# NF4 weights from four two-slope activations and two clamps, in place of a slope and five bumps

### What does this kernel compute?

```python
x = layernorm(x + attn(x))                 # 16 heads, rotary, causal, 1024 wide
x = layernorm(x + fake_quant(x) @ fake_quant(ctx))
def dequant4(codes, absmax):               # codes int32 0..15, one absmax for each 64 inputs
    w = NF4[codes].reshape(o, i // 64, 64) * absmax[:, :, None]
    return w.reshape(o, i)
Wg, Wu, Wd = dequant4(g...).T, dequant4(u...).T, dequant4(d...).T    # 1024x2752, 1024x2752, 2752x1024
y1 = x @ Wg + x @ g_lora_a @ g_lora_b
y2 = x @ Wu + x @ u_lora_a @ u_lora_b
x3 = relu(y1) * y2
x = layernorm(x + x3 @ Wd + x3 @ d_lora_a @ d_lora_b)
```

### What does the change do?

- NF4(code) becomes, up to a factor UNIT that is put into other operands, `prelu(prelu(prelu(code)))` plus `prelu(clamp_a(code))` plus `clamp_b(code)` plus a constant. ScalarE runs four Prelu for a tile, VectorE one clamp and two additions, GpSimd one clamp and the multiplication by the scale.
- The rows of the weights are dealt to the partitions so that one 128x1024 (or 128x512) tile of scales serves 2 to 8 tiles of weights; 16 loads of scales replace 132.
- The work goes tile by tile, not in pairs. The projections hold 28 tiles, the attention 8, the quantized product 2, the feed-forward 28. All 22 tiles of down are stored and loaded again.
- The two head halves of Q and K lie in 64 partitions each, so the scores use 64 rows, and the masked copies of Q go; the copies that gather Q and K are twice as many and half as tall.

```diff
-SPILL = 16
+SPILL = FT
-A_DUOS = 9
-B_DUOS = 6
-X_DUOS = 1
+A_TILES = 28
+B_TILES = 8
+X_TILES = 2
-CODES = 6
-ACCS = 4
+CODES = 4
+SCALES = 3
+BUFS = 2
+STAGES = 2
+AHEAD = 3
...
+    def bend(self, act, p, j):
+        kind, scale, _, alpha = SLOPES[j]
+        slot = p % BUFS
+        src = (self.code[:, p % CODES], self.bent[:, slot], self.bent[:, slot], self.clamp_a[:, slot])[j]
+        out = (self.bent[:, slot], self.bent[:, slot], self.term_a[:], self.term_b[:])[j]
+        done = (self.first_bent, self.second_bent, self.a_ready, self.b_ready)[j]
+        self.nc.scalar.activation(out, src, ACT.Prelu, bias=self.bias[:, j:j + 1], scale=scale, alpha=alpha
+                                  ).then_inc(done, 1)
...
+        p, j = divmod(stage, STAGES)
+        if p == 0 and j == 0:
+            self.first_bend(act, 0)
+            self.second_bend(act, 0)
+        if j == 0:
+            if p + 1 < TILES:
+                self.first_bend(act, p + 1)
+            act.wait_ge(self.second_bent, p + 1)
+            wait(act, self.a_added, p)
+            self.bend(act, p, 2)
+        else:
+            if p + 1 < TILES:
+                self.second_bend(act, p + 1)
+            act.wait_ge(self.clamp_a_ready, p + 1)
+            wait(act, self.b_added, p)
+            self.bend(act, p, 3)
...
+    def first_clamp(self, dve, p):
+        dve.wait_ge(self.code_landed[p % CODES], 16 * (p // CODES + 1))
+        wait(dve, self.b_ready, p - BUFS + 1)
+        self.nc.vector.tensor_scalar(self.clamp_a[:, p % BUFS], self.code[:, p % CODES], CLAMP_A[1], CLAMP_A[0],
+                                     ALU.min, ALU.max).then_inc(self.clamp_a_ready, 1)
...
+            self.nc.vector.scalar_tensor_tensor(out=total, in0=self.term_a[:], scalar=OFFSET, in1=total,
+                                                op0=ALU.add, op1=ALU.add).then_inc(self.a_added, 1)
             return
...
+        self.nc.vector.tensor_tensor(self.ring[:, p % RING], self.term_b[:], total, ALU.add).then_inc(self.b_added, 1)
...
+    def clamp(self, pool, p):
+        src, slot = self.code[:, p % CODES], p % BUFS
+        pool.wait_ge(self.code_landed[p % CODES], 16 * (p // CODES + 1))
+        wait(pool, self.b_added, p - BUFS + 1)
+        self.nc.gpsimd.tensor_scalar(self.sum[:, slot], src, CLAMP_B[1], CLAMP_B[0], ALU.min, ALU.max
+                                     ).then_inc(self.clamp_b_ready, 1)
...
+    def scale(self, pool, p):
...
+        self.nc.gpsimd.tensor_tensor(slot, slot, rows, ALU.mult).then_inc(self.weight_ready, 1)
...
-RUNS = [6, 4, 1, 0, 5, 5, 1, 0, 5, 6, 6, 6]
+RUNS = [8, 7, 2, 1, 6, 7, 2, 1, 6, 6, 6, 4]
...
-            nc.gpsimd.tensor_scalar(q_first[:], qT[:], head_mask[:, 0:1], 0.0, ALU.mult, ALU.add).then_inc(q_ready, 1)
-            pool.wait_ge(q_ready, 1)
-            nc.gpsimd.tensor_scalar(qT[:], qT[:], head_mask[:, 1:2], 0.0, ALU.mult, ALU.add).then_inc(q_ready, 1)
...
+                rows = slice(h % 2 * HD, (h % 2 + 1) * HD)
+                nc.tensor.matmul(score[:, h % 2], qT[rows, h // 2], kT[rows, h // 2], start=True, stop=False)
...
-            down(rest[:2])
-            down(by[AHEAD[1]:14])
+            down(by[10:14])
...
             down(by[14:])
-            down(rest[2:4])
-            down(rest[4:])
```

More of the change, by code:

```diff
@@ L44, with group_of, visit_of @@
 TILES = len(GU_TILES) + FT
-DUOS = TILES // 2
-SPILL = 16
+SPILL = FT
 RING = 16
-A_DUOS = 9
-B_DUOS = 6
-X_DUOS = 1
-EARLY = A_DUOS + B_DUOS + X_DUOS
+A_TILES = 28
+B_TILES = 8
+X_TILES = 2
+EARLY = A_TILES + B_TILES + X_TILES
 LATE = 11
-CODES = 6
-ACCS = 4
[L56 to L68, removed]
-]
-STEPS = len(BUMPS)
-LINEAR = 4
+CODES = 4
[3 more added lines that the diff above has]
+AHEAD = 3
+assert EARLY <= RING + SPILL
+DOWN_GROUPS = [(0, 8), (8, 8), (16, 4), (20, 2)]
+SLOPES = [
+    ("u", -0.13756461441516876, 0.5990722179412842, 0.936927855014801),
+    ("u", -1.3091703653335571, 0.36565372347831726, 1.2283164262771606),
+    ("a", -9.506756782531738, 7.82009744644165, 1.1132519245147705),
+    ("b", 0.19405053555965424, -1.8693650960922241, 1.3472281694412231),
+]
+OFFSET = -6.412272930145264
+CLAMP_A = (6.93408727645874, 11.634881019592285)
+CLAMP_B = (0.8552981019020081, 13.752264976501465)
+UNIT = -0.15513597428798676
+def group_of(p):
+    n = (p - SPILL) % TILES
+    if n < len(GU_TILES):
+        return 2 * GU_TILES[n][0] + GU_TILES[n][1]
+    f = n - len(GU_TILES)
+    return 2 * len(CHUNKS) + max(g for g, (first, _) in enumerate(DOWN_GROUPS) if first <= f)
+VISITS = [p for p in range(TILES) if p == 0 or group_of(p) != group_of(p - 1)]
+def visit_of(p):
+    return max(v for v, first in enumerate(VISITS) if first <= p)
 def wait(eng, sem, value):
@@ L90, in __init__ @@
         self.code = sb("code", [P, CODES, W], I32)
-        self.acc = sb("acc", [P, ACCS, W])
+        self.bent = sb("bent", [P, BUFS, W])
+        self.clamp_a = sb("clamp_a", [P, BUFS, W])
+        self.sum = sb("sum", [P, BUFS, W])
+        self.scale_rows = sb("scale_rows", [P, SCALES, W])
         self.ring = sb("ring", [P, RING, W])
-        self.bias = sb("term_bias", [P, STEPS])
-        self.first_term_slot = sb("first_term", [P, W])
-        self.second_term_slot = sb("second_term", [P, W])
@@ L101, in __init__ @@
-        self.linear_ready = sem("linear_ready")
-        self.step_done = sem("step_done")
+        self.scale_landed = [sem(f"scale_landed{i}") for i in range(SCALES)]
+        self.clamp_a_ready = sem("clamp_a_ready")
+        self.clamp_b_ready = sem("clamp_b_ready")
+        self.first_bent = sem("first_bent")
+        self.second_bent = sem("second_bent")
+        self.a_ready = sem("a_ready")
+        self.b_ready = sem("b_ready")
+        self.a_added = sem("a_added")
+        self.b_added = sem("b_added")
@@ L127, in load_scales @@
[L127 to L137, removed]
@@ L161, in term @@
-    def term(self, act, stage):
[L163 to L174, removed]
@@ L178, in step, with load_codes, load_scales @@
-    def step(self, dve, stage):
-        duo, j = divmod(stage, STEPS)
+    def load_codes(self, eng, p):
+        if p >= CODES:
+            eng.wait_ge(self.first_bent, p - CODES + 1)
+            eng.wait_ge(self.clamp_a_ready, p - CODES + 1)
+            eng.wait_ge(self.clamp_b_ready, p - CODES + 1)
+        eng.dma_start(self.code[:, p % CODES], self.codes[p]).then_inc(self.code_landed[p % CODES], 16)
+    def load_scales(self, eng, p):
+        if p not in VISITS:
+            return
+        v = VISITS.index(p)
+        if v >= SCALES:
+            eng.wait_ge(self.weight_ready, VISITS[v - SCALES + 1])
+        n = (p - SPILL) % TILES
+        wide = CHUNKS[GU_TILES[n][0]] if n < len(GU_TILES) else W
+        eng.dma_start(self.scale_rows[:, v % SCALES, 0:wide], self.scales[group_of(p), :, 0:wide]
+                      ).then_inc(self.scale_landed[v % SCALES], 16)
@@ new lines, in store, with feed @@
+    def store(self, eng, p):
+        eng.wait_ge(self.weight_ready, p + 1)
+        eng.dma_start(self.spill[p], self.ring[:, p % RING]).then_inc(self.spill_stored[p], 16)
+    def feed(self, eng, p):
+        if p + AHEAD < TILES:
+            self.load_codes(eng, p + AHEAD)
+            self.load_scales(eng, p + AHEAD)
+        if 0 <= p - AHEAD < SPILL:
+            self.store(eng, p - AHEAD)
+    def bend(self, act, p, j):
[6 more added lines that the diff above has]
+                                  ).then_inc(done, 1)
@@ new lines, in first_bend, with second_bend @@
+    def first_bend(self, act, p):
+        act.wait_ge(self.code_landed[p % CODES], 16 * (p // CODES + 1))
+        wait(act, self.a_ready, p - BUFS + 1)
+        self.bend(act, p, 0)
+    def second_bend(self, act, p):
+        act.wait_ge(self.first_bent, p + 1)
+        self.bend(act, p, 1)
+    def term(self, act, stage):
+        p, j = divmod(stage, STAGES)
[14 more added lines that the diff above has]
+            self.bend(act, p, 3)
@@ new lines, in first_clamp @@
+    def first_clamp(self, dve, p):
[3 more added lines that the diff above has]
+                                     ALU.min, ALU.max).then_inc(self.clamp_a_ready, 1)
+    def step(self, dve, stage):
+        p, j = divmod(stage, STAGES)
+        total = self.sum[:, p % BUFS]
+        if stage == 0:
+            self.first_clamp(dve, 0)
+        if j == 0 and p + 1 < TILES:
+            self.first_clamp(dve, p + 1)
@@ L226, in scale @@
[L226 to L231, removed]
+        if 0 <= p - RING < SPILL:
+            dve.wait_ge(self.spill_stored[p - RING], 16)
+        elif p - RING >= SPILL:
+            dve.wait_ge(self.weight_used, p - RING - SPILL + 1)
@@ new lines, in scale @@
+    def scale(self, pool, p):
+        v, n = visit_of(p), (p - SPILL) % TILES
+        pool.wait_ge(self.b_added, p + 1)
+        pool.wait_ge(self.scale_landed[v % SCALES], 16 * (v // SCALES + 1))
+        slot, rows = self.ring[:, p % RING], self.scale_rows[:, v % SCALES]
+        if n < len(GU_TILES):
```

(129 more changed lines are left out.)

197 lines of the change are left out of this document (58 added, 139 removed).

### Where does the old version spend its time?

How to read it: one execution, slowest core, us unless ns; L and a number is a source line. 1 busy time by engine, 2 the same in 40 slices (tenths; PEclk the granted TensorE clock), 3 DMA queues, 4 the chain that set the end, 5 groups by cost and what they waited for, 6 DMA issues and landing times. The chain is left out here.

```text
span 558.5 us, 4313 instructions; the slowest of 8 cores (539.7 to 558.5 us)
## 1 busy us (share of the span) xinstructions
PE 407.6 (73%) x1088; PEld 197.7 (35%) x1094; DVE 468.9 (84%) x478; ACT 364.5 (65%) x379; POOL 396.0 (71%) x243
## 2 busy tenths in 40 slices
PE   2895879969999676686766138959964759467894
PEld 1342724554444234344522015323321223144361
DVE  1778067939788799999999797898999999999994
ACT  3725042715877585857786548877988888888860
POOL 5376108444677797696999608799899999998950
PEclk9987768878888987988697576979977787769997
DMA  8999968797797796572789105998897878677900
GB/s 235 295 266 237 287 175 226 222 299 224 223 297 227 234 266 215 190 200 55 214 259 234 66 1 149 279 321 215 207 228 211 197 219 214 192 191 174 284 37 39
DMA packets 35448, 115.93 MB, mean 208 GB/s; under 512 B 5632, under 2 KB 6784, under 8 KB 35360
## 3 DMA queue, kind: packets, MB, share of 16 engines
q1 hardware_dynamic: 33696, 109.37, 70.1%
q10 hardware_dynamic: 1728, 6.29, 4.1%
HBM read 104.11 MB, written 8.91 MB: 202 GB/s over the span
## 5 line engine op out<-in xcount | busy, mean ns | idle before, releaser
L171 ACT ACTIVATE terms<-code,term_bias 128x1024 f32<-128x1024 int32 x264 | 293.3, 1117 | 114.7 <-DVE acc L196 109.7
L196 DVE SCALAR_TENSOR_TENSOR acc<-terms,acc 128x1024 f32<-128x1024 f32 x264 | 310.4, 1217 | 29.4 <-ACT terms L171 20.9
L231 POOL TENSOR_TENSOR ring<-acc,ring 128x1024 f32<-128x1024 f32 x65 | 175.4, 2720 | 107.6 <-DVE acc L196 78.2
L971 PE MATMUL gu<-ring,x2T 128*128 128x512 f32 (+1 forms) x192 | 98.0, 664 | 37.7 <-POOL ring L231 37.7
L386 PE MATMUL qkv_acc<-x_all,w_qkv_slots 128*128 128x512 f32 x128 | 72.0, 732 | 17.0 <-DMA w_qkv_slots<-in_w_qkv 17.0
L214 POOL TENSOR_SCALAR acc<-code 128x1024 f32<-128x1024 int32 x66 | 74.0, 1122 | 14.3 <-DMA code<-in_codes 9.2
L224 POOL TENSOR_TENSOR acc<-acc,first_term 128x1024 f32<-128x1024 f32 x33 | 80.5, 2441 | 4.1 <-ACT first_term L158 1.6
L184 DVE SCALAR_TENSOR_TENSOR acc<-second_term,acc 128x1024 f32<-128x1024 f32 x33 | 73.3, 2221 | 10.6 <-POOL second_term L219 10.3
L971 PEld LDWEIGHTS gu<-ring,x2T 128*128 128x128 f32 x192 | 41.7, 227 | 90.9 <-issue 54.7
L388 PE MATMUL qkv_acc<-w_qkv_slots,x_all 128*128 128x512 f32 x128 | 65.7, 684 | 1.3 <-DMA w_qkv_slots<-in_w_qkv 1.3
L386 PEld LDWEIGHTS qkv_acc<-x_all,w_qkv_slots 128*128 128x128 f32 x128 | 29.3, 232 | 57.9 <-issue 39.0
(11 more groups left out here) (112 smaller groups left out, 336.9 us busy)
## 6 DMA issues: line engine op xcount, KB each, us to landing
ring<-in_scales SPq DMA_DIRECT2D x132, 256.0 KB, 8.3
code<-in_codes SPq DMA_DIRECT2D x54, 512.0 KB, 6.0
w_qkv_slots<-in_w_qkv SPq DMA_DIRECT2D x24, 512.0 KB, 12.4
spill<-ring SPq DMA_DIRECT2D x16, 512.0 KB, 9.6
late<-spill SPq DMA_DIRECT2D x16, 512.0 KB, 10.1
code<-in_codes ACTq DMA_DIRECT2D x12, 512.0 KB, 10.7
ctx_raw<-in_ctx SPq DMA_DIRECT2D x8, 512.0 KB, 4.6
wo_slots<-in_w_o SPq DMA_DIRECT2D x8, 512.0 KB, 7.7
```

The source lines that it names most:

```text
L171: self.nc.scalar.activation(self.terms[:, t % 2], self.code[:, p % CODES], ACT.Relu, scale=BUMPS[j][0], bias=self.bias[:, j:j + 1]).then_i ...
L196: self.nc.vector.scalar_tensor_tensor(out=acc, in0=self.terms[:, t % 2], scalar=BUMPS[j][2], in1=acc, op0=ALU.min, op1=ALU.add).then_inc(s ...
L231: self.nc.gpsimd.tensor_tensor(slot, self.acc[:, p % ACCS], slot, ALU.mult).then_inc(self.weight_ready, 1)
L971: last = nc.tensor.matmul(to, x2T[:, kt], tile[:, k * wide:(k + 1) * wide], start=kt == 0, stop=False)
```

### How long did it take before?

| what | us |
|---|---|
| median of 3 runs | 558.75 (550.64 to 560.47) |
| the profiled execution, span of its slowest core | 558.5 |
| spans of its 8 cores | 539.7 to 558.5 |
| busy: PE, DVE, ACT, POOL | 407.6, 468.9, 364.5, 396.0 |
| projections | 0 to 190 |
| attention with the output projection | 190 to 302 |
| quantized product | 302 to 335 |
| feed-forward | 335 to 558.5 |
| DMA, bytes moved | 115.93 MB, mean 208 GB/s |

### What happened to the run time?

Change in run time: -8.0%.

The changed kernel took 510.7 and 511.8 us (median of all four executions 517.55). Against the kernel before (median 557.48 us of 4) the ratio is 0.920, 95% interval 0.908 to 0.932: about 45 us less. Executions in which one die ran longer at a lower clock, or that lie over 1.5% above the fastest of their kernel, are left out of ratios and ranges: two of the four here, and three of four, the profiled one among them, of the kernel with 132 full-width loads put back.

What follows compares the result with a forecast made beforehand. VectorE was taken to bound attention and feed-forward, with TensorE busiest in the projections; ScalarE becomes the bound afterwards. The sum was 558.75 - 38 - 24 + 8, about 505 us, with 482 to 535 in 8 of 10 cases.

Steps and rivals of the forecast that it cites:

- VectorE bounds the kernel before, ScalarE the one after: Attention and feed-forward: VectorE's 5.9 us a tile falls to 3.5; ScalarE at 4.5 becomes the bound, taken as 4.8.
- Feed-forward minus 38: Feed-forward: 28 tiles at 4.8 us take 134 us, where 34 took about 187; TensorE gives back some: minus 38 us.
- Bytes as a side matter: Projections: codes, stores and the fewer scales together move some 4 MB more, at a DMA share of 0.88.
- Projections plus 8: Projections: ten more tiles fit the engines, but some 4 MB more at DMA share 0.88 cost 8 us.
- Attention and product minus 24: Attention and quantized product: 14 tiles of 5.9 us become 10 of 3.5, 48 us less VectorE work: minus 24 us.
- The heads' chain as the new bound: Attention and quantized product: the heads' chain and TensorE's 57 of 85 us then bound it, limiting the gain to 24 us.
- Even scores: Attention scores, and the gathers: time about even, no term in the sum.
- Prelu at twice the price: ScalarE: Prelu costs two passes, 9 us a tile; feed-forward 65 us more than before, kernel about 640 us.
- a table load at each Exp: Attention: a table load between each Exp and Prelu takes the attention's gain only, kernel about 530 us.

### Why was the prediction right, and where its terms were off?

The forecast was 505 us (482 to 535) and faster with chance 0.9; about 511 us were measured. The main cause is that two limits of the gate and up stretch (from the first transpose of the feed-forward to the last matmul on a gate or up weight) were lifted together: VectorE's 5.9 us a tile, and the bytes of 132 repeated scale loads. Each alone gives nothing there. Gate and up took 173.9 us before and 145.9 after, 28 of the 45 us gained (phases here are medians of the eight cores). With VectorE's two passes put back alone it took 189.1 and the kernel 583.5 us. With the loads put back alone it took 176.3, in an execution of 599.7 us; the kernel took 584.65 at best. With the loads of the kernel before cut to an eighth and VectorE left as it was, it took 176.8. Another 12 us do not hang on either: they go with four tiles that the kernel before still made behind the heads of the attention and the changed one makes elsewhere, which the traces show and no run tried by itself.

- **VectorE bounds the kernel before, ScalarE the one after.** Right for VectorE: 3.5 us a tile were forecast and 1.22 + 1.22 + 1.09 measured. ScalarE's four activations took 1.10 to 1.14 us each. It bounds gate and up only with 34 tiles there (146 of 157 us busy, 4.6 us a tile). With 28 tiles the stretch took 5.2 us a tile, with ScalarE busy 122 of 143 us and TensorE 118. VectorE waited 9.7 us for TensorE to free a ring slot, so TensorE seems to hold it in part; no run tried that.
- **Feed-forward minus 38, as 34 tiles in 187 us become 28 in 134.** The cheaper tile gave its part, but the count was misread. In the kernel before, gate and up has 28 tiles too. The other six, of down, were finished behind its last matmul at 514.3 us, the fifth of them at 545 us. That end took 44.2 us before and 42.0 without the six tiles, with VectorE busy 36.2 and then 5.0 of it: they gave 2 us. Gate and up gave 28, and on the slowest core both together 34. Six tiles of gate and up moved back from the projections left the kernel at the same 511 us: gate and up 10.6 us more, the projections 10.3 less.
- **Bytes as a side matter.** This step failed, and it bears on the main cause. The prediction weighed only the sum of bytes in the projections and left the loads out of the feed-forward. With the loads back the DMA engines were busy 0.99 of the projections at 274 GB/s and 0.88 of gate and up, and VectorE waited 61.7 us there for scales. The same loads at an eighth of the width, same places and waits, took 27 and 25 us less in the two stretches, and the whole kernel 543.6 us in place of 584.65.
- **Projections plus 8.** Measured 183.5 to 185.1, plus 1.6. Two large terms cancel: in the kernel before, narrow loads alone take the projections to 154.8, 29 us less, and in the changed kernel something spends that again. Six of its ten more tiles are worth 10 us, with their codes. The other 20 us were not taken apart; four more tiles, more stores and the halved copies of Q and K are among what else differs.
- **Attention and product minus 24.** Measured minus 15, and none of it in the heads: 87.3 us before, 87.8 after, although VectorE's busy time fell from 78.9 to 59.9 of 85 us. All of the gain lies behind them, 59.9 to 44.8 us. There the kernel before had four tiles left, and VectorE was busy 26.7 of the 27 us of the output projection; after, it was busy 1.0 of 17. With VectorE's old time per tile put back this stretch took 47.7 us, so 12 of the 15 us do not come from the cheaper tile. The traces point to the four tiles that moved.
- **The heads' chain as the new bound.** The heads did not get shorter at all. With VectorE's passes put back they took 104.2 us, so VectorE still counts in them. What holds them at 87 us in the changed kernel stays open. Doing GpSimd's clamp and multiplication of a tile ahead of the next context tile took 5 us of it.
- **Even scores.** At the same clock they are: two score matmuls on 64 rows took 1.12 us, as two on 128 rows did, both at a granted clock of 1.00. But the clock was not the same. In the stretch of the heads it was 0.68, and 0.80 before (0.66 to 0.71 and 0.80 to 0.88 over the eight cores); these are means of times at 1.2 and at 2.4 GHz. So the median score matmul took 1053 ns, where it had taken 697, and two at 0.50 took 2.07 us. From 210 to 220 us and from 250 to 260 the clock was 0.50, the lower level throughout, with TensorE busy 9.2 and 9.6 of 10 us. Whether the 64-row form brings the lower clock was not tried.
- **Prelu at twice the price, or a table load at each Exp.** Neither came. Four Prelu took 1103 to 1141 ns where the Relu before took 1117, and ScalarE loaded a table twice in the whole kernel, as before. By the Trainium skill, "ScalarE activation tables: per-element evaluation and per-set limits", What a function is on this engine, the function read does not change an instruction's cost with the same operands, and functions of one set need no load between them. The trace agrees on the cost (1141 ns for the Prelu and 1138 for the Relu that read the codes and write to SBUF), and Prelu and Exp took turns in the heads without a load.

The total came out near the forecast partly by luck, since errors cancelled: on the median core the feed-forward was forecast 8 us too good, attention and product 9 too good, projections 6 too bad. The forecast gain was 54 us, and about 45 came.

### What carries over to other kernels?

Where an engine is busy 0.94 of a stretch and the DMA engines 0.81, do not read the second as slack: price the stretch once by each limit alone. A fifth of the bytes of one stretch was cut here (47 to 38 MB in the projections with narrow loads alone, 29 us), and the changed kernel, with ten more tiles there, takes as long for them as the kernel before, so that neither shows in the total. Ask of every moved piece what it costs where it goes; here six tiles of gate and up cost 10 us in either place. Count the tiles up to the last matmul that needs them: six tiles behind it cost 2 us, and 12 us went with four behind the heads.

### What did the runs show of the hardware?

- VectorE's clamp from SBUF to SBUF takes 0.69 us at best and up to 2.84. Its 66 instructions (min/median/max ns, first and last start) in the kernel after:

```profile
L214 DVE TENSOR_SCALAR clamp_a<-code x66: 679/686/2844, 5.1 to 445.4; 128x1024 f32<-128x1024 int32 x66
```

  The median, 686 ns, is little over half of an addition of two tensors, one of them in PSUM, 1220 ns. By the Trainium skill, "VectorE: DVE Perf Modes", Mode 2×_2P, an operation with one tensor source in SBUF gets two results a cycle, and one with two tensor sources or with its source in PSUM can't. The trace agrees, but the addition is both, so it does not tell the two apart. The six longest, 2480 to 2844 ns, each lie beside GpSimd's multiplication for 1.9 us or more; those of 679 to 690 ns for 0.7 us at most. One of 2840 ns began at 199.97 us, while GpSimd multiplied from 199.73 to 202.26.
- A load in which 64 partitions take the same row counts in full, each copy of the row by itself. Two such loads of 256 KB a tile, in place of two of 32 KB, raised the bytes moved from 97 to 127 MB and those read from HBM from 82 to 112 MB, and the kernel from 543.6 to 584.65 us.
- A float32 score matmul of 512 columns takes the same time on 64 rows as on 128 at the same granted clock: two took 1.12 us either way at 1.00. At 0.50 two on 64 rows took 2.07 us.
